# Gathering all of tiles 2 and 3 in place of one-hot look-ups

**Profile.** How to read it: one execution, slowest core, us unless ns; L and a number is a source line. 1 busy time by engine, 2 the same in 40 slices (tenths; PEclk the granted TensorE clock), 3 DMA queues, 4 the chain that set the end, 5 groups by cost and what they waited for, 6 DMA issues and landing times.

```text
span 242.6 us, 4953 instructions
## 1 busy us (share of the span) xinstructions
PE 219.9 (91%) x1821; PEld 162.6 (67%) x1821; DVE 182.0 (75%) x308; ACT 171.9 (71%) x303; POOL 105.4 (43%) x102
## 2 busy tenths in 40 slices
PE   4979779859989995999999799999999999999996
PEld 4979643425656563776777477677767778778795
DVE  1689997995996999999696998968899686523010
ACT  4996954876579999797959888796867575485003
POOL 4778777474676778787776653000000000000000
PEclk9999995895999999999999999999999999999999
DMA  5920000269360510100240000003100000000000
GB/s 151 240 60 11 8 9 8 62 136 267 88 180 7 110 15 5 38 8 5 61 65 5 5 4 8 0 0 92 20 0 3 0 0 0 4 0 0 3 0 0
DMA packets 21743, 10.19 MB, mean 42 GB/s; under 512 B 11368, under 2 KB 20605, under 8 KB 21720
## 3 DMA queue, kind: packets, MB, share of 16 engines
q1 hardware_dynamic: 18584, 9.08, 15.4%
q0 software_dynamic: 3136, 0.81, 3.7%
HBM read 8.57 MB, written 1.31 MB: 41 GB/s over the span
## 4 chain that ended last, share of the span: by engine, by line
PE 66%; DVE 15%; ACT 10%; issue 7%; DMA 1%; DVEq 0%; ACTq 0%
PE s_bank L978 15%; PE g_bank L961 8%; PE l_bank L934 7%; PE l_bank L936 7%; PE l_bank L935 7%; DVE w_sb L692 5%; PE b_bank L914 3%; DVE z L756 3%; PE l_bank L942 2%; ACT z_hi L555 2%; PE turn_bank L901 2%; PE l_bank L929 2%; DVE z_lo L766 2%; PE l_bank L932 1%; PE turn_bank L879 1%
## 5 line engine op out<-in xcount | busy, mean ns | idle before, releaser
L368 POOL DMA_INDIRECT feat<-tbl,ids_sb x98 | 105.2, 1074 | 43.3 <-issue 17.4
L555 ACT ACTIVATE z_hi<-z 128x512 fp32r<-128x512 f32 x104 | 63.6, 631 | 9.1 <-DVE z L756 6.7
L756 DVE TENSOR_TENSOR z<-factors,b_bank 128x512 f32<-128x512 f32 x88 | 60.2, 684 | 12.8 <-ACT factors L447 10.0
L766 DVE TENSOR_TENSOR z_lo<-z,z_hi 128x512 fp32r<-128x512 f32 x88 | 60.4, 687 | 3.0 <-ACT z_hi L555 2.9
L978 PE MATMUL s_bank<-g,w_sb 128*128 128x128 f32 x312 | 48.5, 282 | 2.6 <-ACT g L564 2.5
L978 PEld LDWEIGHTS s_bank<-g,w_sb 128*128 128x128 f32 x312 | 43.0, 192 | 8.6 <-issue 5.2
L934 PE MATMUL l_bank<-z_hi,w_hi 128*128 128x512 f32 x88 | 44.9, 510 | 0.0
L564 ACT ACTIVATE g<-g_bank 128x640 f32<-128x640 f32 x32 | 22.5, 702 | 19.7 <-PE g_bank L961 19.5
L936 PE MATMUL l_bank<-z_hi,w_lo 128*128 128x512 f32 x88 | 35.0, 398 | 0.0
L935 PE MATMUL l_bank<-z_lo,w_hi 128*128 128x512 f32 x88 | 34.7, 395 | 0.0
L961 PE MATMUL g_bank<-diag,xit 64*128 64x160 f32 x256 | 26.1, 322 | 0.5 <-ACT g L564 0.4
(11 more groups left out here) (180 smaller groups left out, 316.9 us busy)
## 6 DMA issues: line engine op xcount, KB each, us to landing
w_sb<-w SPq DMA_DIRECT2D x3, 832.0 KB, 5.6
feat<-tbl,ids_sb POOLq DMA_INDIRECT x98, 2.5
lines<-line SPq DMA_DIRECT2D x4, 320.0 KB, 2.2
diag<-lines SPq DMA_DIRECT2D x32, 40.0 KB, 2.2
wt_sb<-wt SPq DMA_DIRECT2D x2, 512.0 KB, 4.4
g<-small SPq DMA_DIRECT2D x1, 770.0 KB
g<-small SPq DMA_DIRECT2D x1, 448.0 KB
w0p<-w_pair SPq DMA_DIRECT2D x1, 448.0 KB
```

The lines of the kernel that those rows point to most:

```text
L368: nc.gpsimd.indirect_dma_start(feat[:, bt % 2, n * D:(n + 1) * D], None, tables[order[n]], bass.IndirectOffsetOnAxis(ids_sb[:, bt, order[n ...
L555: nc.scalar.activation(z_hi[:, s % RING, :], z[:, at, :], ACT.Copy).then_inc(rounded, 1)
L756: nc.vector.tensor_tensor(target, one, other, ALU.mult).then_inc(product, 1)
L766: nc.vector.tensor_sub(low[rows, s % RING, :], z[rows, SPLITS[s] % Z_RING, :], z_hi[rows, s % RING, :].bitcast(f32)).then_inc(remainder, 1)
```

**Starting point.**

| | before |
|---|---|
| median of 3 runs | 244.0 us (242.44 to 244.19) |
| the profiled execution | 244.5 us |
| its span | 242.6 us |
| TensorE (PE) busy | 219.9 us, 91% |
| VectorE (DVE) busy | 182.0 us, 75% |
| ScalarE (ACT) busy | 171.9 us, 71% |
| GpSimd (POOL) busy | 105.4 us, 43% |
| mean granted clock | 0.972 |

**Computes.**

```python
e = jnp.stack([tbl_f[ids[:, f]] for f in range(39)], axis=1)     # 512 x 39 x 16
X0 = Xi = e
for W in (W0, W1):                        # (39*39, 128) and (39*128, 128)
    z = jnp.einsum('bmd,bnd->bdmn', X0, Xi)
    z = z.reshape(512, 16, -1)
    Xi = jnp.einsum('bdp,po->bod', z, W)
    res.append(Xi)
z = jnp.sum(jnp.concatenate(res, axis=1), axis=-1)               # 512 x 256
h = jnp.concatenate([z, dense_ctx], axis=1)                      # 512 x 272
h = jnp.maximum(h @ W_top1 + b_top1, 0.0)
h = jnp.maximum(h @ W_top2 + b_top2, 0.0)
y = h @ W_top3
```

**Modification.** LOOKS becomes 19, 19, 0, 0: tiles 2 and 3 have no look-ups, no id turns, no matches and no `embed`, and all of their 39 fields are gathered, 118 gathers in all. The 21st to 40th gather (tile 1) have no wait any more; from the 41st on, two are let go for each step of layer 1 in place of one for each step from the 31st on. The cuts of tile 3 become 20 and 30. The rounding and splitting of the first layer's weights (w0_hi, w0_lo, w0_rest) comes ahead of tile 0's split on ScalarE and VectorE, and tile 1's `embed` comes behind it. The matmuls that keep TensorE busy ahead of the loop write another bank.

```diff
-LOOKS = [19, 19, 10, 10]
+LOOKS = [19, 19, 0, 0]
-CUTS = [[19, 34], [26, 33], [22, 31], [22, 31]]
-MATCH_RING = [4, 4, 5, 3]
+CUTS = [[19, 34], [26, 33], [22, 31], [20, 30]]
 FREE_FIRST = 8
-BETWEEN, BETWEEN_FROM = 2, 13
-LATE_FROM = 4
+LATE_FROM = 0
 WARM = (9, 2, 2)
-PACED_FROM = 30
+PACED_FROM = 40
+PACE = (1, 2)
...
                     for n in range(max(lo, LOOKS[bt]), hi):
                         if bt == 0 and sent >= FREE_FIRST:
                             pool.wait_ge(looked_up, sent - FREE_FIRST + 1)
-                        if bt and sent < PACED_FROM:
-                            pool.wait_ge(looked_up, BETWEEN * (sent - BETWEEN_FROM))
                         if bt and sent >= PACED_FROM:
-                            pool.wait_ge(l1_used, sent - PACED_FROM + 1)
+                            pool.wait_ge(l1_used, (sent - PACED_FROM) * PACE[0] // PACE[1] + 1)
                         nc.gpsimd.indirect_dma_start(
...
             act.wait_ge(zero_src, 1)
             zero_diag(0)
-            embed(0)
-            keep_top(0, 0)
-            embed(1)
             zero_diag(1)
             act.wait_ge(w0_summed, 1)
             nc.scalar.activation(w0_hi[:], w0p[:], ACT.Copy).then_inc(w0_rounded, 1)
+            embed(0)
+            keep_top(0, 0)
             keep_next(0, 0)
             for k in range(1, len(groups[0])):
                 keep_top(0, k)
                 keep_next(0, k)
+            embed(1)
...
-            for k in range(len(looks)):
-                match(k, 0, look_blocks[k] if k < 3 else LATE_FROM)
-                if k == 1:
-                    dve.wait_ge(w0_in, 32)
-                    nc.vector.tensor_add(w0p[:], w0p[:], w0m).then_inc(w0_summed, 1)
+            for k in range(2):
+                match(k, 0, look_blocks[k])
+            dve.wait_ge(w0_in, 32)
+            nc.vector.tensor_add(w0p[:], w0p[:], w0m).then_inc(w0_summed, 1)
+            if late:
+                match(2, 0, LATE_FROM)
+            split_w0()
             for k in range(len(groups[0])):
                 rest_hi(0, k)
                 rest_mid(0, k)
...
-            split_w0()
-            match(3, LATE_FROM, look_blocks[3])
+            if late:
+                match(2, LATE_FROM, look_blocks[2])
             take_x(0, CB, chunk0_taken)
...
             pe.wait_ge(ids_taken, len(ids_jobs))
-            look_up(2, 0, look_blocks[2])
-            look_up(3, 0, LATE_FROM)
+            if late:
+                look_up(2, 0, LATE_FROM)
             pe.wait_ge(consts_in, 32)
-            pe.wait_ge(embedded, 4)
-            keep_warm(WARM[0])
+            pe.wait_ge(embedded, embeds[0])
+            keep_warm(WARM[0], b_bank[0])
             for k in range(XJ):
                 turn_x(0, k)
-            look_up(3, LATE_FROM, look_blocks[3])
-            keep_warm(WARM[1])
+            if late:
+                look_up(2, LATE_FROM, look_blocks[2])
+            keep_warm(WARM[1], b_bank[0])
+            pe.wait_ge(embedded, embeds[1])
```

More of the change, by code:

```diff
@@ L81 @@
 FILL_B = 3
-EMBED_AT = [8, SPT + 2]
+EMBED_AT = [10, SPT + 2]
 SPLIT_AT = [[], [8, 14, 19], [9, 16, 22], [9, 16, 22]]
@@ L131, in build @@
     class_blocks = [blocks_of[lo] for lo, hi in classes]
-    assert LOOKS[0] == LOOKS[1] == small and classes[0][1] < LOOKS[2] == LOOKS[3] <= LOOK_SPLIT + 1
+    assert LOOKS[0] == LOOKS[1] == small and max(LOOKS[2:]) <= min(LOOK_SPLIT, classes[0][1])
     look_banks = [(0, LOOK_SPLIT), (LOOK_SPLIT, small)]
@@ L136, in build @@
     ids_jobs += [(t, j) for t in range(2, TILES) for j in range(len(ids_groups[t]))]
-    ids_done = [4, 2 * len(ids_groups[0]), len(ids_jobs), len(ids_jobs)]
+    ids_done = [4, 2 * len(ids_groups[0]), len(ids_jobs)]
     groups = [list(zip([0] + cuts, cuts + [F])) for cuts in CUTS]
-    looks = [(0, *classes[0]), (0, *classes[1]), (2, *classes[0]), (2, classes[1][0], LOOKS[2])]
-    look_class = [0, 1, 0, 1]
+    looks = [((0, 1), *classes[0]), ((0, 1), *classes[1])]
+    late = tuple(t for t in range(2, TILES) if LOOKS[t])
+    if late:
+        assert all(LOOKS[t] == LOOKS[late[0]] for t in late)
+        looks.append((late, 0, LOOKS[late[0]]))
+    look_class = [0, 1, 0][:len(looks)]
+    embeds = [sum(len(banks) for banks in ((0, 0), (0, 0), *((0,) if LOOKS[q] else () for q in range(2, TILES)))[:t + 1])
+              for t in range(TILES)]
     look_blocks = [class_blocks[k] for k in look_class]
@@ L235, in build @@
         ids_top = mem.bitcast(bf16).rearrange("p (h t f w) -> p h t f w", h=2, t=TILES, w=2)
-        ids16 = [lodge(home, (hi - lo) * P)[0:LOOK_P].bitcast(mybir.dt.int16).rearrange("p (t n b) -> p t n b", t=2, b=P)
-                 for home, (t, lo, hi) in zip(("g", "factors", "wt1", "g"), looks)]
-        one_hot_mem = [[lodge(home, (looks[k][2] - looks[k][1]) * P) for home in names]
+        look_words = [len(ts) * (hi - lo) * P // 2 for ts, lo, hi in looks]
+        ids16 = [lodge(home, words)[0:LOOK_P].bitcast(mybir.dt.int16).rearrange("p (t n b) -> p t n b", t=len(look[0]), b=P)
+                 for home, words, look in zip(("g", "factors", "wt1"), look_words, looks)]
+        one_hot_mem = [[lodge(home, look_words[k]) for home in names]
                        for k, names in enumerate((("z", "z", "wt2", "z"), ("w1", "w1", "w1", "factors")))]
[L240 to L244, removed]
+        for words in look_words[2:]:
+            one_hot_mem.append([homes[home][:, at:at + words] for home in ("z", "wt2")
+                                for at in range(0, homes[home].shape[1] - words + 1, words)][:look_blocks[2]])
+        match_ring = [len(mem) for mem in one_hot_mem]
+        one_hot = [[mem[0:LOOK_P].bitcast(bf16).rearrange("p (t n b) -> p t n b", t=len(ts), b=P)
+                    for mem in one_hot_mem[k]] for k, (ts, lo, hi) in enumerate(looks)]
         b_bank = [bank(f"b_bank{j}") for j in range(B_RING)]
@@ L463, in take_ids @@
                 act.wait_ge(ids_turned, job + 1)
-                k = next(k for k, look in enumerate(looks) if look[0] <= t < look[0] + 2 and look[1] <= lo < look[2])
-                nc.scalar.activation(ids16[k][:, t - looks[k][0], lo - looks[k][1]:hi - looks[k][1], :],
+                k = next(k for k, look in enumerate(looks) if t in look[0] and look[1] <= lo < look[2])
+                nc.scalar.activation(ids16[k][:, looks[k][0].index(t), lo - looks[k][1]:hi - looks[k][1], :],
                                      ids_banks[job % len(ids_banks)][0:LOOK_P, 0:(hi - lo) * P].rearrange(
@@ L495, in keep_top @@
                 if lo < LOOKS[bt]:
-                    act.wait_ge(embedded, (2, 4, 5, 6)[bt])
+                    act.wait_ge(embedded, embeds[bt])
                 if hi > LOOKS[bt]:
@@ L599, in _ @@
                 for t, at in zip((2, 3), EMBED_AT):
-                    if s == at:
+                    if s == at and t in late:
                         embed(t)
@@ L659, in rest_hi @@
                 if lo < LOOKS[bt]:
-                    dve.wait_ge(embedded, (2, 4, 5, 6)[bt])
+                    dve.wait_ge(embedded, embeds[bt])
                 if hi > LOOKS[bt]:
@@ L687, in match @@
                         dve.wait_ge(ids_taken, ids_done[k])
[L688 to L692, removed]
+                    if k == 2 and c == 0:
+                        dve.wait_ge(looked_up, first_match[1])
+                    if c >= match_ring[k]:
+                        dve.wait_ge(looked_up, first_match[k] + c - match_ring[k] + 1)
+                    nc.vector.tensor_scalar(one_hot[k][c % match_ring[k]].rearrange("p t n b -> p (t n b)"),
                                             ids16[k].rearrange("p t n b -> p (t n b)"),
@@ L782, in _ @@
                 bt, v = divmod(s, SPT)
+                if s == 0:
+                    dve.wait_ge(looked_up, first_match[-1])
                 if s < STEPS:
@@ L848, in look_up @@
             def look_up(k, first, end):
-                t0, lo, hi = looks[k]
+                ts, lo, hi = looks[k]
                 for c in range(first, end):
                     pe.wait_ge(matched, first_match[k] + c + 1)
-                    for t in range(t0, t0 + 2):
+                    for j, t in enumerate(ts):
                         banks = look_banks if t < 2 else [(0, LOOKS[t])]
                         for n in range(lo, hi):
-                            bank = next(j for j, b in enumerate(banks) if b[0] <= n < b[1])
+                            bank = next(x for x, b in enumerate(banks) if b[0] <= n < b[1])
                             at = (n - banks[bank][0]) * PARTS * D
                             last = nc.tensor.matmul(looked_banks[t][bank][:, at:at + PARTS * D],
-                                                    one_hot[k][c % MATCH_RING[k]][:, t - t0, n - lo, :],
+                                                    one_hot[k][c % match_ring[k]][:, j, n - lo, :],
                                                     table_top[look_class[k]][:, :, n - lo, c, :, 1],
@@ L954, in g_block @@
```

(15 more changed lines are left out.)

**Forecast.** GpSimd's gathers were taken to bound tile 3: from 24.27 us, 103 x 1.25 + 5.9 us puts the last start at 158.9 us, tile 3 7.2 us later, put at 6 us. Predicted 250.0 us, range 244.5 to 254.5.

**Effect.** Run time went up by 5.7%.

| | before | after |
|---|---|---|
| median | 243.86 us (10 runs, 242.26 to 249.46) | 256.98 us (10 runs, 256.01 to 258.62) |
| ratio | 1 | 1.0568, 95% interval 1.0533 to 1.0604 |
| the profiled execution, its span | 244.5 us, span 242.6 | 257.49 us, span 255.7 |
| TensorE busy | 219.9 us | 218.4 us |
| VectorE busy | 182.0 us | 174.0 us |

Some executions, of whichever kernel, run some per cent longer at a lower clock, as the one of 249.46 us did, and the ratios leave these out.

What follows compares the result with a forecast made beforehand.

Steps and rivals of the forecast that it cites:

- GpSimd becomes the limit, and the gain at the start is lost in a wait: GpSimd's 20 added gathers delay TensorE's turn of tile 3 by 7.2 us; the start's 3 us are lost waiting.
- the row of gathers: GpSimd, from the 15th gather at 24.27 us: 103 x 1.25 + 5.9 us, last start 158.9, landing 161.4 us.
- last discount: At the end of the sum: tile 3's point moves 7.2 us later, but the slowdown is put at 6 us.
- one slow stretch: GpSimd from 80.58 to 115.21 us: 23 gathers took 34.6 us, 1.51 each, adding about 5.9 us.
- 14 us: GpSimd's row with every gather at the mean, 1.074 + 0.30 us: 14 us in place of the 6 us chosen.
- Behind it TensorE has no idle time to give back: TensorE after the wait for tile 3's features: no idle time there to make up the 7.2 us delay.
- the lower bound of 1.3 us: GpSimd's row with every gather at 1.25 us from start to start: only 1.3 us, against the 6 us chosen.
- The first product of the loop some 3 us forward: Start of the main loop: removing 18 matches with their id turns and look-ups brings its first product some 3 us forward.
- The claim that tile 0's last gathered fields would hold the start: Start of the kernel: after the change tile 0's last gathered fields, not VectorE's matches, hold the start; no size given.
- The way to a faster kernel: GpSimd's gathers all at 1.25 us from 3.0 us on: last lands at 151.8, time 241.6 us; over 1% faster 0.06.

**Why the prediction was right in direction and wrong in size.**

The main cause: GpSimd issues one gather at a time, 118 in place of 98, with no pause but 0.30 us between two, and the last one started at 162.75 us where it had started at 147.72 us. TensorE waits for it, and turns tile 3's features at 167.21 us in place of 156.78. With the 20 added gathers left out, and all else as changed, the kernel took 241.85 us in place of 256.98.

**GpSimd becomes the limit, and the gain at the start is lost in a wait: right.** That was the mechanism forecast, and why "slower" was given 0.80. The size, 6 us, was less than half of the 13.1 us, and three terms of its sum account for that, 6 + 3.2 + 2.7 + 1.2 = 13.1 us: the row of gathers (3.2 us short at TensorE's turn of tile 3), the clock behind the wait (2.7 us, left out), and a last discount (1.2 us).

**The row of gathers was mis-sized.** The forecast priced the 103 gathers behind the 15th at 1.25 us each, the quickest pace, and added 5.9 us for one slow stretch. The row took 138.1 us and not 134.6, and began 0.3 us later, so the last gather started at 162.75 and not at 158.9 us. All outside that one stretch had been priced at the quickest gather, yet the trace before already had the next five starts, from 24.27 to 31.27 us, at 1.40 us each. Long gathers came in other stretches too (1.80 us at 24.61 us, 1.77 at 145.29). Priced at the mean gather of the trace before, 1.37 us from start to start, the same sum had given 14 us; the forecast named that and put it aside, but the 1.34 us that a gather then took lay nearer to it than to 1.25. VectorE's step on tile 3's last fields thus moved by 11.0 us in place of 7.2, and TensorE's turn by 10.4.

**"Behind it TensorE has no idle time to give back": nothing was given back, but a term was missing.** After 3.96 us of idle time TensorE ran at a mean granted clock of 0.56 for 7 us, so the work from tile 3's turn to the end took 88.5 us in place of 85.8. With matmuls of no use put ahead of the wait it took 85.8 us again. The page "TensorE: Matmul & The Clock Gate" of the Trainium skill (section "What's actually happening") has it that "the default state is throttled, and activity releases the throttle"; by that rule the slow stretch belongs behind the wait, and the trace agrees.

**The last step, from 7.2 us down to 6 us, was a discount that no row asked for.** It leaned towards the lower bound of 1.3 us, at which every gather takes 1.25 us from start to start. No run came near it: with 118 gathers the row behind the 15th took 1.32 to 1.34 us for each gather, and 1.40 us in the kernel with 10 left out. Had the rest been kept at the sum, with the missing 2.7 us, it would have given 243.9 + 7.2 + 2.7 = 253.8 us. The measured 256.98 lies above the range, whose top was 254.5.

**"The first product of the loop some 3 us forward": wrong.** It came 1.1 us forward (39.13 us against 40.27). The claim that tile 0's last gathered fields would hold the start was right, but I had not carried it through: their last gather started at 31.83 us, against 31.27 before, and VectorE, freed of 18 matches, waited 5.25 us for it. The weights' split, moved forward, didn't pay: with it and tile 1's `embed` back at their old places the loop began 0.7 us earlier, and the time was 256.62 us, which can't be told apart from 256.98.

**The way to a faster kernel** that the forecast named asked for gathers of 1.25 us from the first on. They were up to 1.80 us long at the start and up to 2.10 us later, and it didn't come about.

**What to carry to other kernels.**

Work that is taken from a busy engine has to be priced on the engine that receives it as a whole row: number x start-to-start time, from the first to the last, against the time at which the last one is needed. The quickest pace is too low a price: at 1.25 us the row of 103 gathers comes out 9.4 us short, and the mean of the trace before, 1.37 us, was nearer to the 1.34 us that it was. Here 20 gathers at 1.34 us outweighed all the matches and look-ups that they replaced. Where such a wait falls on TensorE, add the stretch of lower clock behind it (2.7 us here), which filler matmuls ahead of the wait gave back, while the wait itself stayed.

**What the runs showed of the hardware.**

Shorter waits of TensorE than that of 3.96 us were followed by a lower clock, too. Ahead of tile 2's turn in the kernel after, TensorE was busy for all of the 3 us from 110 us on, then idle for 2.55 us; from 115.7 to 119 us its granted clock was 0.56, and the turn took 1.08 us. In the kernel with 10 gathers left out it was idle for 2.17 us ahead of tile 3's turn, and the granted clock was 0.73 and then 0.75 up to 166 us, and 1.00 from there. Behind 0.37 us of idle time in the kernel before, and 0.64 us in the one with filler matmuls, the same turn took its 0.63 us and the next one 0.66.

Gathers differ in length, from 0.94 to 2.10 us in the kernel after. In its trace, the gather that starts at 107.68 us takes 2.10 us, where the median is 0.94 to 0.95. VectorE beside it is at two operations in a row whose inputs all lie in SBUF:

```profile
107.68 0.69 DVE L763 TENSOR_TENSOR z<-factors 128x512 f32<-128x512 f32 x1
108.28 0.69 DVE L773 TENSOR_TENSOR z_lo<-z,z_hi 128x512 fp32r<-128x512 f32 x1
```

Most products read one operand from PSUM (b_bank). This one, once in seven steps, reads `factors` alone, and a subtraction of two SBUF tensors follows it directly. In the kernel with 10 gathers left out, four of the six longest, 2.18, 2.10, 2.24 and 2.10 us, start at 93.23, 103.58, 140.66 and 150.07 us, within 0.1 us behind such a product (93.15, 103.56, 140.63, 150.05). But such a start isn't enough. In the kernel after, seven gathers start within 0.11 us behind such a product: one took 2.10 us, four 1.39 to 1.49 us, and two, at 131.10 and 157.75 us, 0.94 and 0.95 us. The page "SBUF — State Buffer" of the Trainium skill (section "Who interferes with whom") has it that a VectorE instruction with two SBUF inputs contends with a GpSimd instruction that reads SBUF. The trace agrees in part: five of those seven gathers were long, but of the 70 gathers from 40 us on that run beside one of the subtractions, which also have two SBUF inputs, 43 took no more than 0.96 us. All this was seen and not tested. VectorE itself was not slowed (687 ns for the subtraction before and after). Why the mean was 1115 ns with 108 gathers, and 1061 with 118, stays open beyond the count of long ones.
